# Cross-attention and quantised feed-forward: front work shared out anew, main-part work at other places

### What is the reference?

```python
# x, ctx: (32, 64, 512)
def attn(xn, ctx):                            # 8 heads of 64 columns
    q = einsum('oi,bil->bol', Wq, xn) + bq    # likewise k, v from ctx
    p = softmax(q_h @ k_h.T / 8)
    return einsum('oi,bil->bol', Wo, p @ v_h) + bo
def dequantize(w, s, z):                      # 128 rows per group
    return (w - repeat(z, 128)) * repeat(s, 128)
x = x + attn(layernorm(x), ctx)
h = layernorm(x)
x = x + (silu(h @ Wgate) * (h @ Wup)) @ Wdown # 512 -> 1792 -> 512
```

### Which lines change?

In the front, up to and including tile 4, ScalarE copies the second half of q and k (`qkT[:, 1, :]`) out of its bank. Its bias is no longer added on VectorE: a matmul of a pair of ones rows with the bias, split into two rows by GpSimd, puts it into the bank. GpSimd also computes the scales' floor and the raised scales; VectorE keeps a reciprocal of 84 columns. Five accumulating loads are issued ahead of the main part where there were four, and the order of the front's steps on each engine is new, as are the counts of `stir`. In the main part bursts, both normalisations, `add_y`, the accumulating loads and the subtractions stand at other places. The diff, cut to its core:

```diff
@@ -64,27 +64,27 @@
...
     for c in range(NCH - 1):
-        q0, t0 = PER * c + (4 if c == 0 else 0), CT * (c + 1)
-        for q, kind, j in ((1, "QK", 1), (5, "M", 0), (8, "SV", 1), (12, "QK", 2), (16, "MA", 1), (19, "SV", 2),
-                           (23, "QK", 3), (27, "MA", 2), (30, "SV", 3), (34, "QK", 4), (38, "MA", 3), (41, "A", 3),
-                           (45, "SV", 4)):
+        q0, t0 = PER * c, CT * (c + 1)
+        for (kind, j), q in zip((("QK", 1), ("M", 0), ("SV", 1), ("QK", 2), ("MA", 1), ("SV", 2), ("QK", 3), ("MA", 2),
+                                 ("SV", 3), ("QK", 4), ("MA", 3), ("A", 3), ("SV", 4)),
+                                (4, 8, 11, 15, 20, 22, 27, 31, 33, 38, 42, 46, 50) if c == 0 else
+                                (0, 4, 9, 14, 17, 19, 25, 28, 30, 35, 38, 40, 43)):
             if t0 + j < NT:
...
-        for j, at in enumerate(((0, 1, 2, 3), (5, 6, 7, 8), (21, 22, 23, 24), (29, 30, 31, 32)) if c == 0 else
-                               ((-5, -4, -3, -2), (5, 6, 7, 8), (13, 14, 15, 16), (27, 28, 29, 30))):
+        for j, at in enumerate(((1, 2, 2, 3), (6, 8, 13, 13), (19, 19, 20, 20), (31, 33, 34, 36)) if c == 0 else
+                               ((-6, -6, -4, -2), (0, 0, 2, 2), (4, 4, 5, 6), (25, 25, 28, 30))):
             if t0 + 1 + j < NT:
...
                     table[PER * c + q] = t0 + 1 + j
-        for j, at in enumerate(((21, 22, 23, 24, 33), (32, 33, 34, 36, 44), (43, 44, 45, 46, 48), (46, 48, 48, 49, 51))
+        for j, at in enumerate(((21, 22, 23, 24, 30), (33, 35, 38, 39, 46), (43, 46, 46, 47, 51), (47, 49, 50, 52, 54))
                                if c == 0 else
-                               ((17, 20, 21, 22, 25), (28, 29, 30, 32, 35), (39, 40, 41, 44, 46), (42, 44, 45, 46, 49))):
+                               ((19, 20, 22, 22, 25), (28, 30, 32, 32, 35), (39, 39, 41, 43, 48), (43, 44, 46, 47, 52))):
             for table, q in zip(norm2_at, at):
...
     for c in range(1, NCH):
-        for i, q in enumerate((18, 29, 37, 40)):
+        for i, q in enumerate((17, 28, 38, 43)):
             y_after[PER * c + q] = CT * (c - 1) + i
@@ -114,9 +114,9 @@
...
     NB = NI // 2
-    add_after = {0: 4, 3: 5, 8: 6, 11: 7, 16: 8, 19: 9, 24: 10, 27: 11, 32: 12, 35: 13}
-    sub_after = {8 * i + 4 + half: (i, half) for i in range(NB) for half in range(2)}
+    add_after = {1: 5, 5: 6, 6: 7, 12: 8, 14: 9, 20: 10, 22: 11, 28: 12, 30: 13}
+    sub_after = {q: divmod(k, 2) for k, q in enumerate((0, 10, 11, 15, 20, 25, 26, 30, 36, 41, 42, 48, 53, 55))}
@@ -153,8 +153,10 @@
...
         s_raw = xn2[:, 1, 0:2 * P].rearrange("r (a p) -> r a p", a=2)
-        b_row = xn2[0:1, 1, 2 * P:2 * P + 4 * D].rearrange("a (m o) -> a m o", m=4)
-        ones = xn2[0:1, 0, 2 * P:3 * P]
+        b_row = xn2[0:2, 1, 2 * P:2 * P + 4 * D].rearrange("a (m o) -> a m o", m=4)
+        b_hi, b_two, ones_r = (xT[0:2, 1, 0, 0, i * P:(i + 1) * P] for i in range(3))
+        ones = xn2[0:2, 0, 2 * P:3 * P]
         qkT = sb("qkT", [P, 2, 2 * NC * D])
@@ -229,6 +231,11 @@
...
                 eng.wait_ge(s_ctx[t % 2], 16 * ((t - PRE) // 2 + 1))
+        def wait_qk(eng, t):
+            eng.wait_ge(s_qk, t + 1 if t <= PRE else PRE + 1 + 2 * (t - PRE))
+            eng.wait_ge(s_qka, min(t, PRE) + 1)
@@ -305,20 +312,21 @@
...
             load_x(4)
+            sync.wait_ge(s_zgu[1], 16)
+            load_zeros(2)
             sync.wait_ge(s_wgu[0], 16)
-            load_zeros(2)
+            load_zeros(3)
             load_ctx(4)
             sync.wait_ge(s_wgu[1], 16)
-            load_zeros(3)
+            load_zeros(4)
             load_x(5)
             sync.wait_ge(s_wgu[2], 16)
+            load_zeros(5)
             load_down(0)
             load_ctx(5)
-            load_zeros(4)
+            load_zeros(6)
             sync.wait_ge(s_wgu[3], 16)
-            load_zeros(5)
             load_x(6)
-            load_zeros(6)
             load_zeros(7)
@@ -363,8 +371,9 @@
...
             for m, v in enumerate((bv, bo)):
-                pool.dma_start(b_row[:, 2 + m, :], v.rearrange("(a o) -> a o", a=1)).then_inc(s_bvo, 16)
-            pool.wait_ge(s_id, 3)
+                pool.dma_start(b_row[0:1, 2 + m, :], v.rearrange("(a o) -> a o", a=1)).then_inc(s_bvo, 16)
+            pool.wait_ge(s_id, 4)
+            pool.tensor_copy(ones_r, ones).then_inc(s_two, 1)
@@ -415,35 +424,69 @@
...
-            def raised():
+            def two_rows():
+                b = b_row[:, 0:2, :]
+                hi, two = (a.rearrange("a (m o) -> a m o", m=2) for a in (b_hi, b_two))
+                pool.wait_ge(s_bias, 32)
+                pool.tensor_copy(hi, b).then_inc(s_two, 1)
+                pool.wait_ge(s_two, 2)
+                pool.tensor_tensor(two, b, hi.bitcast(F32), ALU.subtract).then_inc(s_two, 1)
+                pool.wait_ge(s_two, 3)
+                pool.tensor_copy(two[0:1], hi[0:1].bitcast(F32)).then_inc(s_two, 1)
+            def prepare():
+                pool.wait_ge(s_scl, 2)
+                pool.tensor_scalar(flat(ab), flat(sg), 0.0, None, ALU.max).then_inc(s_pr, 1)
+                pool.tensor_scalar(flat(sp_), flat(sg), 0.0, None, ALU.min).then_inc(s_pr, 1)
+                pool.wait_ge(s_pr, 2)
+                pool.tensor_tensor(flat(ab), flat(ab), flat(sp_), ALU.subtract).then_inc(s_pr, 1)
                 pool.wait_ge(s_pr, 3)
-                pool.tensor_copy(sp_[:, :, :, :], fl[:, :, :].unsqueeze(2).to_broadcast([P, 2, NG, NI])).then_inc(s_low, 1)
+                pool.tensor_tensor(big[:, :, 0:2, :], ab[:, :, 0:2, :], ab[:, :, 2:4, :], ALU.add).then_inc(s_pr, 1)
+                pool.wait_ge(s_pr, 4)
+                pool.tensor_tensor(fl[:, :, :], big[:, :, 0, :], big[:, :, 1, :], ALU.add).then_inc(s_pr, 1)
+                pool.wait_ge(s_pr, 5)
+                pool.tensor_scalar(fl[:, :, :], fl[:, :, :], 2.0 ** -32, 1e-37, ALU.mult, ALU.max).then_inc(s_pr, 1)
+                pool.wait_ge(s_pr, 6)
+                floor = fl[:, :, :].unsqueeze(2).to_broadcast([P, 2, NG, NI])
+                pool.tensor_tensor(ab[:, :, :, :], ab[:, :, :, :], floor, ALU.subtract).then_inc(s_pr, 1)
+                pool.wait_ge(s_pr, 7)
+                pool.tensor_scalar(flat(ab), flat(ab), 0.0, 2.0, ALU.is_lt, ALU.mult).then_inc(s_pr, 1)
+                pool.wait_ge(s_pr, 8)
+                pool.tensor_tensor(ab[:, :, :, :], ab[:, :, :, :], floor, ALU.mult).then_inc(s_pr, 1)
+                pool.wait_ge(s_pr, 9)
+                pool.tensor_tensor(flat(sp_), flat(sg), flat(ab), ALU.add).then_inc(s_pr, 1)
...
-                pool.wait_ge(s_pr, 6)
+                pool.wait_ge(s_inv, 1)
                 pool.tensor_tensor(ratio[:, :, :, :], sp_[:, :, 0:NG - 1, :], ab[:, :, 1:NG, :], ALU.mult).then_inc(s_low, 1)
                 pool.tensor_scalar(half_g[:, :], sp_[:, 0, NG - 1, :], 0.5, None, ALU.mult).then_inc(s_low, 1)
-                pool.wait_ge(s_low, 3)
+                pool.wait_ge(s_low, 2)
                 pool.tensor_tensor(last_u[:, :], half_g[:, :], sp_[:, 1, NG - 1, :], ALU.mult).then_inc(s_prep, 1)
...
-            for t in range(PRE):
+            rstd(0, 0)
+            two_rows()
+            for t in range(1, PRE):
                 rstd(0, t)
...
             add_weights(0)
-            raised()
-            add_weights(1)
             weigh(1)
             rstd(1, 0)
-            add_weights(2)
+            add_weights(1)
+            prepare()
             weigh(2)
             rstd(1, 1)
+            add_weights(2)
+            ratios()
             weigh(3)
+            rstd(0, 4)
+            rstd(1, 2)
             add_weights(3)
-            rstd(1, 2)
-            rstd(0, 4)
             rstd(1, 3)
-            ratios()
+            add_weights(4)
@@ -475,7 +518,7 @@
...
             for m, v in enumerate((bq, bk)):
-                load(s_bias, b_row[:, m, :], v.rearrange("(a o) -> a o", a=1))
+                load(s_bias, b_row[:, m, :], v.partition_broadcast(2))
             load(s_wsm2, wraw[:, 2, :], Wv)
@@ -560,7 +603,14 @@
...
+            def take_qk(t):
+                act.wait_ge(s_bQK, t + 1)
+                if t >= 1:
+                    act.wait_ge(s_bS, t)
+                act.copy(qkT[:, 1, :], banks[:, pair("QK", t) + 1, :]).then_inc(s_qka, 1)
             norm1(0)
+            take_qk(0)
             norm1(1)
@@ -570,20 +620,23 @@
...
             act.copy(sd[:, :, :].rearrange("p g c -> p (g c)"), banks[:, 4, ng:ng + NI * NC]).then_inc(s_scl, 1)
+            take_qk(1)
+            norm1(3)
...
             take_v(0)
-            norm1(3)
+            take_qk(2)
             take_a(0)
...
             take_a(1)
+            take_qk(3)
             power_of(2)
+            norm2(0)
             take_v(2)
-            norm2(0)
+            take_x(0)
+            take_a(2)
             power_of(3)
-            take_a(2)
-            take_x(0)
             norm2(1)
@@ -602,6 +655,8 @@
...
```

(106 more changed lines are left out.)

### What does the profiler show before the change?

One profiled execution on the slowest core, in us unless ns is written; L12 is line 12 of the kernel. 1 busy time (PEld: TensorE's weight loads), 2 busy tenths in 40 slices (PEclk: granted clock), 3 DMA queues, 4 the chain that ended last, 5 costly groups with the idle time before them and its releaser, 6 DMA issues.

```text
span 430.9 us, 10700 instructions
## 1 busy us (share of the span) xinstructions
PE 407.9 (95%) x4228; PEld 316.6 (73%) x4228; DVE 325.3 (75%) x578; ACT 320.8 (74%) x529; POOL 252.4 (59%) x266
## 2 busy tenths in 40 slices
PE   7878988998999899999999999999999999999994
PEld 4656666776777677777777877777877888888872
DVE  4688557888987768788887677787887667667676
ACT  2337877786877688777688888687788998988970
POOL 3434486698666745575564854765566555555561
PEclk8899999999999999999999999999999999999999
DMA  7698899999900010102000000000000000001003
GB/s 216 162 224 193 196 276 273 299 334 221 306 28 24 2 26 2 26 2 76 27 26 26 2 2 25 26 2 26 26 26 2 2 1 18 8 24 49 2 0 97
DMA packets 27287, 35.55 MB, mean 83 GB/s; under 512 B 2366, under 2 KB 18918, under 8 KB 27238
## 3 DMA queue, kind: packets, MB, share of 16 engines
q1 hardware_dynamic: 19282, 27.43, 19.7%
q0 software_dynamic: 7456, 7.34, 10.8%
q10 hardware_dynamic: 500, 0.11, 0.1%
HBM read 30.62 MB, written 4.25 MB: 81 GB/s over the span
## 4 chain that ended last, share of the span: by engine, by line
PE 73%; DVE 10%; DMA 7%; issue 4%; ACT 2%; POOL 1%; SPq 1%; POOLq 0%; DVEq 0%; ACTq 0%
PE banks L745 21%; PE banks L747 19%; PE banks L758 10%; PE banks L759 10%; PE banks L643 4%; DMA yT<-in_L_ffn_down_z 4%; DMA wgu<-in_L_ffn_up_w 3%; DVE yT L1020 3%; PE banks L683 2%; DVE st L907 2%; PE banks L672 2%; PE banks L653 2%; PE banks L661 1%; DVE t_sb L1005 1%; PE banks L710 1%
## 5 line engine op out<-in xcount | busy, mean ns | idle before, releaser
L539 ACT ACTIVATE banks<-banks,ratio 128x512 f32<-128x512 f32 x336 | 207.7, 661 | 43.5 <-PE banks L747 33.6
L1020 DVE SCALAR_TENSOR_TENSOR yT<-banks,sd,yT 128x512 f32<-128x512 f32 x208 | 154.4, 748 | 51.7 <-PE banks L759 50.9
L745 PE MATMUL banks<-xT,wgu 128*128 128x512 f32 x448 | 181.8, 406 | 6.7 <-DVE t_sb L1005 6.7
L747 PE MATMUL banks<-xT,wgu 128*128 128x512 f32 x448 | 175.1, 391 | 0.0
L402 POOL TENSOR_TENSOR t_sb<-t_sb,u_sb 128x512 f32<-128x512 f32 x56 | 74.2, 1325 | 63.7 <-DVE t_sb L1005 63.6
L745 PEld LDWEIGHTS banks<-xT,wgu 128*128 128x128 f32 x448 | 84.1, 188 | 27.8 <-issue 8.2
L747 PEld LDWEIGHTS banks<-xT,wgu 128*128 128x128 f32 x448 | 84.3, 188 | 15.3
L758 PE MATMUL banks<-hr,wd 128*128 128x512 f32 x224 | 89.3, 398 | 2.6 <-POOL hr L415 1.6
L759 PE MATMUL banks<-hr,wd 128*128 128x512 f32 x224 | 87.5, 391 | 0.0
L415 POOL TENSOR_TENSOR hr<-t_sb,hr 128x512 fp32r<-128x512 f32 x56 | 72.2, 1289 | 5.1 <-ACT hr L561 0.7
L758 PEld LDWEIGHTS banks<-hr,wd 128*128 128x128 f32 x224 | 42.0, 188 | 17.5 <-DVE yT L1020 8.1
(11 more groups left out here) (91 smaller groups left out, 364.3 us busy)
## 6 DMA issues: line engine op xcount, KB each, us to landing
wgu<-z_out SPq DMA_DIRECT2D x14, 512.0 KB, 11.9
x_sb<-in_x SPq DMA_DIRECT2D x16, 256.0 KB, 5.3
out<-x_sb SPq DMA_DIRECT2D x16, 256.0 KB, 2.3
wgu<-in_L_ffn_gate_w POOLq DMA_DIRECT2D x7, 512.0 KB, 10.3
wgu<-in_L_ffn_up_w POOLq DMA_DIRECT2D x7, 512.0 KB, 11.5
wd_in<-in_L_ffn_down_w SPq DMA_DIRECT2D x7, 512.0 KB, 13.4
yT<-in_L_ffn_down_z SPq DMA_DIRECT2D x7, 512.0 KB, 9.3
ctx_sb<-in_ctx SPq DMA_DIRECT2D x12, 256.0 KB, 3.9
```

The source lines that it names most:

```text
L539: act.activation(banks[:, bank, :], banks[:, bank, :], ACT.Copy, scale=ratio[:, m, g, it:it + 1]).then_inc(done[n % 2], 1)
L745: pe.matmul(banks[:, bank, :], w, xT[:, c % 2, 0, g, :], start=g == 0, stop=False, skip_group_check=True)
L747: pe.matmul(banks[:, bank, :], w, xT[:, c % 2, 1, g, :], start=False, stop=True, skip_group_check=True).then_inc(full[n % 2], 1)
L1020: dve.scalar_tensor_tensor(y, bank, sd[:, it, b:b + 1], y, ALU.mult, ALU.add).then_inc(s_free, 1)
```

### What were the times without the change?

| | |
|---|---|
| median of 2 runs | 432.74 us (431.67 to 433.82) |
| the profiled execution, its own time | 432.79 us |
| its span in the profile | 430.9 us |
| mean granted TensorE clock | 0.992 of full |
| TensorE matmul (PE) busy | 407.9 us, 95% |
| TensorE weight load (PEld) busy | 316.6 us, 73% |
| VectorE (DVE) busy | 325.3 us, 75% |
| ScalarE (ACT) busy | 320.8 us, 74% |
| GpSimd (POOL) busy | 252.4 us, 59% |
| bytes moved by DMA | 35.55 MB |

### What was predicted before the run?

The prediction took TensorE to bound the kernel, with only its gaps to be saved after 43.91 us. It summed 432.7 - 2.5 (front) - 1.5 (main part) - 0.7 (other gaps) = 428.0 us, range 423.5 to 432.5.

### Did it help?

Slower: a run takes 0.53% more time than it did.

| | before | after |
|---|---|---|
| median of the timed runs | 431.91 us (30 runs, 430.17 to 436.62) | 434.24 us (31 runs, 432.78 to 437.15) |
| ratio to before | | 1.0053, 95% interval 1.0038 to 1.0068 |
| the profiled execution, its own time | 432.79 us | 433.37 us |
| its span | 430.9 us | 431.3 us |
| mean granted TensorE clock | 0.992 | 0.980 |

The changed kernel is slower by 0.5%, 2.3 us; the interval lies wholly above 1. The mean granted clock is lower after the change, but the time doesn't follow it: eight of the changed kernel's runs had a clock of 0.990 or more, and their median is 434.3 us.

A forecast was written before the change was run, and what follows sets the result against it.

The forecast's parts named there:

- the front ends 2.5 us earlier: Front: first feed-forward matmul 2.5 us earlier, from two projection waits (1.4 us) and scale work taken off VectorE (1.1 us).
- the new places are worth 1.5 + 0.7 us: Main part: 1.5 us from moved statistics, subtractions and the fifth accumulating load around 53.67 us, plus 0.7 us from other gaps.
- the other gaps: Main part: TensorE's idle gaps apart from the stretch around 53.67 us, counted as 0.7 us saved.
- The counter-case: First subtraction, at place 0: VectorE waits there past 52 us for a later-requested transfer, front's gain lost, time 434 us.

### Why was the prediction wrong?

**Forecast: 428.0 us, 1% faster, in a range of 423.5 to 432.5. Measured: 434.24 us, 0.5% slower.**

**The main cause.** The front's new order on GpSimd issues the second, third and fourth accumulating load of the weights 6.6 to 7.6 us later (26.29 us for the second where it was 18.67 us), because they stand behind weighings of the attention and behind the scale work that was moved there. SyncE waits for these loads before it asks for the following ones: the first down weights were asked for at 41.71 us and not at 35.41. The accumulating loads from the fifth on are issued no later than before (46.05 us for the fifth, 47.54 before), but the transfers behind them are short of what the new main part needs, and it runs into zeros that have not landed: TensorE stood 3.40 us and 1.45 us between 68 and 76 us. In its first 60 us the changed kernel moved 198 GB/s; it was 210 with the second and third load put back, and 230 with the old front. With the second and third load put back to their old places, and the whole rest of the change kept, the kernel took 428.56 us, 5.7 us less; by the ratios to the kernel before on the same chip, 0.9901 and 1.0053, it is 6.6 us. With the same loads put late in a kernel that has the old front and the new main part, the time rose from 426.11 to 430.91 us.

**The step "the front ends 2.5 us earlier" failed, and in sign.** It counted what VectorE gets rid of (0.71 us of wait for each of two projections, 1.1 us of scale work) and put the other engines' new orders at nothing. The trace after shows the wait of the projection gone, and the first feed-forward matmul 4.6 us later: TensorE stood 1.0 us for the bias rows that GpSimd makes, 1.6 us for a weighing, and 2.60 us (0.53 before) in the middle of a row of matmuls. What each of these is worth was not tried, but for the 1.6 us: with the wait for the weighing gone the start stayed (48.86 us). Nor is the start what counts, as the step took for granted: the kernel with the two loads put back starts its feed-forward at 51.03 us, later still, and is the faster one. The front alone, with the old main part, cost 7.4 us (439.76 against 432.40 us). By the kernels with loads moved, an estimated 5 to 7 us of that are the late issues. What is left between the kernel with early loads (428.56 us) and the one with the old front (426.11 us) is 2.5 us; their intervals overlap, so it may be less or nothing, and the fourth load, issued at 44.79 us in the one and at 37.05 us in the other, is part of it. Which other part of the front's order costs anything was not found: with GpSimd's ratios put behind that weighing the time was 434.33 us, and with both halves of q and k on VectorE again 434.17 us, neither told apart from the changed kernel.

**The step "the new places are worth 1.5 + 0.7 us" had the right direction and too small a size.** The new main part alone, with the old front, took 426.11 us against 432.40 us: 6.3 us, not 2.2. The prediction had looked at one wait of 2.15 us; the list of waits before shows 6.7 us in seven waits of the gate and up matmuls for the gating product, and the new places leave 0.5 us of it. The term of 0.7 us for "the other gaps" was the most undersized: from the first gating product of the second chunk to the end, where hardly any weights are still coming in, the new places save 4.7 us (270.8 where it was 275.5), in each of the six kernels that have them. Which of the tables does it was not tried apart, and the waits that the profile lists for TensorE after 110 us (2.0 us for the gating product before, none after) account for less than half of it.

**The counter-case had the number, and only in part the way to it.** It said that VectorE would stand at the first subtraction, until after 52 us, for a transfer asked for later, that the front's gain would be lost, and that the time would be 434 us; 434.24 us was measured. The load of down weights was indeed asked for 6.3 us later. But in the changed kernel's trace VectorE stood only 0.58 us at the first subtraction, which began at 49.74 us, and 4.16 us at the next pair; and there was no gain of the front to lose. That the number fits so well is partly luck. Where the zeros for the first pair were asked for later still, it stood at that very place: 6.56 us in the kernel with the old front and late loads (asked for at 43.24 us; 42.26 in the changed kernel), and 6.99 us in the one with GpSimd's ratios put later (45.45 us). The prediction saw the later request and did not follow it to its source. With the new order of the loads on SyncE and the old front the load of down weights went out at 33.70 us, earlier than the 35.41 of before; it is GpSimd's order that makes it late.

"All idle time that the change can reach is hardly more than 2% of the run" bounds a gain, and the half of the change that gained kept within it (1.5%). It bounds no loss, and so gave no reason to end the range at 432.5 us.

### What carries over to other kernels?

Where weights stream in for a quarter of the run, an engine that issues loads is part of the supply, however idle it looks: before moving work onto it, or a load behind a wait for other engines, write down the time at which each load is issued before and after. A later start of the matmuls is not yet a loss, and an earlier one not a gain; here the kernel with the latest start was 5.7 us faster than one that started 2.5 us sooner, because two of its loads were issued 6.3 us earlier. And when a change is made of two halves, time each alone: this one was 6.3 us of gain hidden under 7.4 us of loss. To see where a gain or loss arises, compare the time left to the end from a point at which the same work is done in both, and not from an instruction that the change itself has moved.

### What did the runs show of the hardware?

TensorE stood in the middle of one row of small matmuls, waiting for nothing that the profile shows ("issue"). The place is nearly the same in all of them: before, the third tile's scores break after 473 matmul records, and in the changed kernel after 471, where the four bias matmuls put the break four matmuls earlier in the row. The length is not the same. Timeline rows of the kernel before, of the changed kernel, and of the changed kernel with two loads issued earlier:

```profile
26.20 0.34 PE L653 MATMUL banks<-qkT 64*64 64x64 f32 x5 [0.53 <-issue]
```

```profile
27.85 0.35 PE L716 MATMUL banks<-qkT 64*64 64x64 f32 x9 [2.60 <-issue]
```

```profile
29.30 0.43 PE L716 MATMUL banks<-qkT 64*64 64x64 f32 x9 [4.50 <-issue]
```

That is 0.53, 2.60 and 4.50 us. It was 1.87 us with the old front and the new main part and 0.34 us with its loads late, 2.33 us in the changed kernel with GpSimd's ratios put later, 3.12 us in the one with both halves of q and k on VectorE, and with the new front and the old main part there is no such break.

The instructions have a DMA queue of their own. On the page of the kernel before it moved 33 packets, 0.54 MB, 16 KB each, and TensorE ran 8456 matmuls and weight loads, 256 for each packet. In the seven traces with a break TensorE goes on 1.2 to 1.5 us after a packet of this queue has ended: before, the packet ran from 23.82 to 24.78 us and the matmuls go on at 26.20; in the changed kernel from 25.52 to 26.49, and on at 27.85; with the two loads early from 26.89 to 27.84, and on at 29.30. Where there is no break the packet had ended at 25.18 us, 1.4 us before that place was reached. So the length of the break goes with how late this packet comes, and it fits the fetch of the next piece of TensorE's program. Each such packet took about 1 us. Why it comes late is not shown. Busy data transfers are not enough as a reason: in the changed kernel they had nearly stopped for the last 1.3 us of the break (15 packets in all), while with two loads early they were busy throughout. The Trainium skill ("Runtime: NRT & Kernel Launch", section "Instruction fetch mechanics") says that an engine's instructions are streamed in through a DMA queue of the sequencer's own, in blocks of 256 instructions, and that the cost of crossing a block is mostly hidden. The fixed place and the 256 for each packet agree with that; at this one block the 0.34 to 4.50 us are not hidden.

After the stand of 2.60 us the granted clock of TensorE was down. Busy us by engine, then clock, DMA share and GB/s, in the changed kernel:

```profile
26.00:28.00 2.00, 0.15 (x9) 0.14 (x8) 0.00 (x0) 0.00 (x0) 2.00 (x4) 1.00 0.16 41
28.00:30.00 2.00, 2.00 (x45) 1.59 (x41) 1.73 (x3) 0.49 (x2) 1.67 (x6) 0.71 0.93 121
30.00:32.00 2.00, 2.00 (x36) 1.34 (x34) 0.53 (x3) 1.82 (x4) 1.67 (x5) 0.50 1.13 224
```

0.50 of full speed is the lower of its two levels, 1.2 GHz where the upper is 2.4 GHz. The 3.40 us wait at 75.67 us was followed by it too: matmuls showed 0.63 us each and not 0.39 us until 80 us, at a granted clock of 0.86 over 70 to 82 us. From 76.82 to 80.25 us there are eight 512-column matmuls, 0.43 us apart where it is 0.23 at full clock, so that wait cost some 1.6 us more than itself. The scores' row that broke at 25 us was followed by about 3.4 us at the lower level, worked out from the three stretches above and the next (0.93 from 32 to 34 us). What this costs in the front is not shown: after the break of 4.50 us the clock was 0.50 from 30 to 36 us, in a kernel that was 5.7 us faster.
